# Row maxima by a transposing reduction, window copies by GpSimd, two batches in turn, and TensorE padded to 1024 instructions per head

### Which function is being tuned?

```python
xn = layernorm(x)
# attention, with learned tables for the clipped distance of two tokens (63 buckets)
attn = einsum('bhid,bhjd->bhij', q * scale, k)
attn = attn + take_along_axis(qL, idx) + swapaxes(take_along_axis(kL, idx))   # biases by distance
attn = softmax(attn, axis=-1)
out  = einsum('bhij,bhjd->bhid', attn, v)
S    = segment_sum(attn over j, by distance)        # 63 sums per row
out  = out + einsum('inbh,hnd->bhid', S, rpe_v_table)
a    = out @ w_proj.T + b_proj
# experts: softmax gate over 64, top 6 per token, at most 64 tokens per expert, SwiGLU; plus a shared expert
x = x + a + y_routed + z_shared
```

### Which lines change?

- The first pass: each of the 16 score tiles goes through one VectorE reduction with `apply_transpose`, which leaves 16 columns in `tops`; no running maximum is kept, and ScalarE no longer copies the first two tiles. One small reduction, one transpose on TensorE, a second reduction and four steps on 32 x 32 follow, and three DMAs write the rows into `Qs` in place of eight matmuls and a ScalarE copy.
- The second pass runs 6 slots behind.
- GpSimd copies the blocks of P into `WP`, in two halves, with half of the indirect DMA of `combine` between them.
- The heads alternate between two batches (`place`), so the distance table `TOE` is loaded at every second head; 4 instead of 6 of the 8 groups of the output projection run ahead of the last heads' end.
- Routing is spread over 28 heads; expert weights are loaded at heads 13, 16, 22 and 24.
- TensorE gets semaphore increments without other use (`pause`), so that a head has 1024 instructions.

```diff
+BLOCK = 1024
+PER_HEAD = 1007
+EXTRA = 9
+START = 58
+RAMP = 54
-LAG = 4
+LAG = 6
-    LISTS = 21
+    LISTS = 25
...
# VectorE, iteration
-                    if on(1) and s >= 2:
+                    if s == 0 and on(0):
+                        dve.wait_ge(s1_read, SLOTS * h + SLOTS)
+                        wait(dve, top_psum, h)
+                        dve.tensor_reduce(top[:, :], tops[:, h % 2, :, :].rearrange("p j c -> p c j"), AX.X, ALU.max).then_inc(top_ready, 1)
+                    if on(1):
                         dve.wait_ge(s1_ready, SLOTS * (h + 1) + s + 1)
-                        dst = accm[:, (c + 1) % 2, 512 * (s % 2):512 * (s % 2) + 512]
-                        dve.wait_ge(s1_read, SLOTS * (h + 1) + max(2, s - 1))
-                        dve.tensor_tensor(dst, PS[:, s % 2, :], dst, ALU.max).then_inc(s1_read, 1)
-                    if s == 0 and on(0):
-                        dve.wait_ge(accT_psum, h + 1)
+                        dve.tensor_reduce(tops[:, (h + 1) % 2, s // 2, 16 * (s % 2):16 * (s % 2) + 16],
+                                          PS[:, s % 2, :].rearrange("p (c i) -> p c i", i=TILE), AX.X, ALU.max,
+                                          apply_transpose=True).then_inc(s1_read, 1)
+                    if s == 1 and on(0):
...
-                        hstep(dve.tensor_reduce(mx[:, 0, :], MISC.rearrange("p (a b) -> p a b", a=NJ), AX.X, ALU.max), 1)
...
+                        dve.tensor_reduce(mx[:, 0, :], PS[0:TILE, 6, 0:P].rearrange("p (g j) -> p j g", g=4), AX.X, ALU.max,
+                                          negate=True).then_inc(top_read, 1)
...
# TensorE, iteration
-                    if s == 3 and on(0):
-                        pe.wait_ge(mparts_ready, h + 1)
-                        for I_ in range(NJ):
-                            ins = mm(MISC[0:3, I_ * P:(I_ + 1) * P], mparts[:, I_, :], identb[:, :], start=I_ % 4 == 0)
-                        ins.then_inc(mrow_psum, 1)
-                    if s == 0 and on(0):
-                        pe.wait_ge(s1_read, SLOTS * h + SLOTS)
+                    if s == 1 and on(0):
+                        pe.wait_ge(top_ready, h + 1)
                         misc_free(h, (dq_copied, h + 4))
-                        for I_ in range(NJ):
-                            ins = pe.transpose(MISC[:, I_ * P:(I_ + 1) * P], accm[:, c % 2, I_ * P:(I_ + 1) * P], ident[:, :])
-                        ins.then_inc(accT_psum, 1)
+                        pe.transpose(PS[0:TILE, 6, 0:P], top[:, :], ident[:, :]).then_inc(top_psum, 1)
...
+                    if s == 11 and h in (-4, -3, -2):
+                        pause(RAMP)
+                    if s >= 12 and h >= 0:
+                        spare = BLOCK - PER_HEAD - (EXTRA if j_r == 2 or h == LISTS else 0)
+                        pause(spare // 4 + (s - 12 < spare % 4))
...
# SyncE, iteration
-                if on(-1):
-                    window_in(h - 1, 0)
+                if on(-1) and fresh(h - 1):
+                    wait(sp, y_psum, h - 1)
...
+                if on(0):
+                    sp.wait_ge(mparts_ready, h + 1)
+                    for n in range(3):
+                        sp.dma_start(Qs[ROW_M + n:ROW_M + n + 1, h % RING, :].rearrange("p (c j) -> p c j", j=TILE),
+                                     mparts[:, n, :]).then_inc(mrow_in, 16)
...
# GpSimd
+            def window(h, part):
+                pool.wait_ge(s2_read, SLOTS * h + 8 * part + 8)
+                if part == 0:
+                    wait(pool, y_psum, h)
+                base = PT[:, 4 * part * (N + P):4 * part * (N + P) + SPAN]
+                src = rows(base, base.offset, [list(base.ap[0]), [N + P, 4], [1, SPAN]])
+                pool.tensor_copy(WP[:, 4 * part:4 * part + 4, :], src).then_inc(win_in[part], 1)
...
+                if 0 <= h - 1 < HEADS:
+                    window(h - 1, 0)
+                if 0 <= h - 1 - hm < tiles:
+                    combine(h - 1 - hm, 1)
+                if 0 <= h - 1 < HEADS:
+                    window(h - 1, 1)
...
# ScalarE, iteration
-                    if s < 2 and on(1):
...
-                        act.activation(accm[:, (c + 1) % 2, 512 * s:512 * s + 512], PS[:, s, :], ACT.Copy).then_inc(s1_read, 1)
-                    if s == 3 and on(0):
...
-                        act.activation(Qs[ROW_M:ROW_M + 3, h % RING, :], MISC[0:3, :], ACT.Copy).then_inc(mrow_ready, 1)
...
# the order of the heads, and the projection
+        def place(h):
+            pair, r = divmod(h, 2 * H)
+            return 2 * pair + r % 2, r // 2
-            early = G * (HEADS - H) // HEADS
+            early = G // 2
```

More of the change, by code:

```diff
@@ L131, in program @@
         PT = sb("PT", [P, TILE + NJ * N + TILE])
-        accm = sb("accm", [P, 2, N])
+        tops = sb("tops", [P, 2, NJ, TILE])
+        top = sb("top", [P, TILE])
         Qs = sb("Qs", [ROWS, RING, N], BF16)
@@ L147, in program @@
         Oev = sb("Oev", [P, 2, 256])
-        mx = sb("mx", [P, 4, NJ])
-        mparts = sb("mparts", [P, NJ, 3], BF16)
+        mx = sb("mx", [TILE, 3, TILE])
+        mparts = sb("mparts", [TILE, 3, TILE], BF16)
         rden = sb("rden", [P, 4, 2])
@@ L207, in program @@
         Z, fz = cut(PT, fz, [P, 1024])
+        XT, fz = cut(PT, fz, [P, 2, 512])
+        QF, fz = cut(PT, fz, [P, 512])
         assert fz <= TILE + NJ * N
         WTf = WT[:, :, :].rearrange("p a b -> p (a b)")
+        CT = WTf[:, 2 * N:3 * N].rearrange("p (a n) -> p a n", a=2)
         WTb = WTf.bitcast(BF16).rearrange("p (r s j n) -> p r s j n", r=3, s=4, j=NJ)
@@ L293, in program @@
             sem("s1_ready"), sem("s1_read"), sem("s2_ready"), sem("s2_read"))
-        accT_psum, mparts_ready, mrow_psum, mrow_ready = (
-            sem("accT_psum"), sem("mparts_ready"), sem("mrow_psum"), sem("mrow_ready"))
+        top_ready, top_psum, top_read, mparts_ready, mrow_in = (
+            sem("top_ready"), sem("top_psum"), sem("top_read"), sem("mparts_ready"), sem("mrow_in"))
         dq_psum, dq_copied, dq_out, dq_in = sem("dq_psum"), sem("dq_copied"), sem("dq_out"), sem("dq_in")
@@ L308, in program @@
         xb_in = [sem(f"xb_in{k}") for k in range(SETS)]
-        rel_done = sem("rel_done")
+        rel_done, paced = sem("rel_done"), sem("paced")
         y_added = sem("y_added")
@@ L326, in routing, with fresh @@
         def routing(h):
-            q, j = divmod(h + 3, 6)
+            q, j = divmod(h + 3, 7)
             return (q, j) if 0 <= q < 4 else (None, None)
+        def fresh(h):
+            return h % 2 == 0 or h == hm - 1
         def after(g, count, n=1):
@@ L437, in load_queries @@
             def load_queries(h):
-                r, b, hh = h % RING, h // H, h % H
+                (b, hh), r = place(h), h % RING
                 tok = slice(b * N, b * N + N)
@@ L458, in shear @@
                 return rows(aj_d, (3 * p + part) * P * N + TILE - 1, [[N - 1, TILE], [TILE * N, 4], [1, N]])
[L460 to L467, removed]
             def iteration(i, c, peeled):
@@ L471, in iteration @@
                 on = lambda n: (not peeled) or 0 <= c + n < HEADS
-                if on(-1):
-                    window_in(h - 1, 0)
-                    own = toe_d[bass.ds((h - 1) % H, 1), 0:SPAN, :].rearrange("a v d -> a (v d)")
+                if on(-1) and fresh(h - 1):
+                    wait(sp, y_psum, h - 1)
+                    own = toe_d[bass.ds(place(h - 1)[1], 1), 0:SPAN, :].rearrange("a v d -> a (v d)")
                     sp.dma_start(TOE[:, :, :].rearrange("p a b -> p (a b)"),
@@ L505, in iteration @@
                                  XNA[:, 4 * h:4 * h + 4, :]).then_inc(rows_out, 16)
-                if 0 <= h + 2 < 24 and (h + 2) % 6 == 0:
-                    q = (h + 2) // 6
+                if 0 <= h + 2 < 28 and (h + 2) % 7 == 0:
+                    q = (h + 2) // 7
                     sp.wait_ge(scores_ready, q + 1)
@@ L517, in iteration @@
                     sp.dma_start(aj_d[t % 2].rearrange("n p x -> p n x"), ajp[:, :, :, :].rearrange("p n j d -> p n (j d)")).then_inc(aj_out, 16)
-                if 0 <= h - (hm - SETS + 1) < SETS - 1:
-                    e = h - (hm - SETS + 1)
-                    sp.wait_ge(rows_out, ROWS_OUT)
[L522 to L525, removed]
+                if h in (13, 16):
+                    sp.wait_ge(rows_out, 16 * (G + 3))
+                    load_w13(sp, {13: 1, 16: 2}[h])
+                    load_w2(sp, {13: 1, 16: 2}[h])
+                if h == 22:
+                    sp.wait_ge(rows_out, ROWS_OUT)
+                    sp.wait_ge(key_ready, 4)
+                    load_w13(sp, 3)
+                    load_w2(sp, 3)
+                if h == 24:
+                    sp.wait_ge(key_psum, 4)
+                    load_w13(sp, 0)
+                    load_w2(sp, 0)
                 if on(4):
@@ L605, in dispatch, with combine @@
                     ).then_inc(xb_in[k], 16)
-            def combine(n):
+            def combine(n, half):
```

(77 more changed lines are left out.)

33 lines of the change are left out of this document (8 added, 25 removed).

### What does the profiler show before the change?

The page is one execution under the profiler, slowest core; times in us unless marked ns, Lnnn a source line. Parts: engine busy times, 40 slices in busy tenths (PEclk is TensorE's granted clock), DMA queues, the critical chain, the costliest instruction groups (busy, mean ns, idle before and its releaser), DMA issues.

```text
span 1713.9 us, 76370 instructions
## 1 busy us (share of the span) xinstructions
PE 1451.0 (85%) x33658; PEld 1000.1 (58%) x33658; DVE 1061.0 (62%) x2333; ACT 920.5 (54%) x1600; POOL 439.2 (26%) x424
## 2 busy tenths in 40 slices
PE   3783688888888888799989888999998888899987
PEld 2441355555556566566658656666666655666666
DVE  6683577676667766766654456666655555666662
ACT  2242265556556555466651356666666555666664
POOL 3452111111011110111234123333333223333331
PEclk9896598899899989999995699999999999999999
DMA  3545466666566656666765467778767767777863
GB/s 85 159 146 152 146 209 211 198 212 209 189 199 204 195 180 196 191 212 214 239 209 155 127 195 229 235 222 247 235 207 214 207 186 213 214 221 220 234 177 125
DMA packets 232917, 335.02 MB, mean 195 GB/s; under 512 B 29937, under 2 KB 151018, under 8 KB 232587
## 3 DMA queue, kind: packets, MB, share of 16 engines
q1 hardware_dynamic: 221114, 323.30, 60.6%
q0 software_dynamic: 11472, 6.83, 2.9%
HBM read 169.52 MB, written 112.89 MB: 165 GB/s over the span
## 4 chain that ended last, share of the span: by engine, by line
PE 58%; DVE 19%; issue 11%; ACT 7%; DMA 2%; SPq 2%; POOL 0%; another core or an unknown queue 0%; ACTq 0%; DVEq 0%; POOLq 0%
PE PS L667 48%; DVE accm L1374 5%; PE PS L912 4%; PE PS L881 4%; DVE mx L1382 4%; ACT Qs L1088 3%; DVE dq_s L1411 2%; ACT PT L1062 2%; SPq L410 1%; DVE KT L1312 1%; ACT dq_e L1092 1%; PE PS L900 1%; DMA dq_s<-dq_d 1%; DVE mparts L1385 1%; DVE mparts L1387 1%
## 5 line engine op out<-in xcount | busy, mean ns | idle before, releaser
L667 PE MATMUL PS<-Qs,Ks 79*32 79x512 bf16 (+31 forms) x11904 | 709.7, 328 | 98.8 <-DVE accm L1374 55.0
L1062 ACT ACTIVATE PT<-PS 128x512 f32<-128x512 f32 x1024 | 584.8, 598 | 374.8 <-PE PS L667 369.0
L1374 DVE TENSOR_TENSOR accm<-PS,accm 128x512 f32<-128x512 f32 x896 | 593.6, 686 | 300.2 <-PE PS L667 283.8
L667 PEld LDWEIGHTS PS<-Qs,Ks 79*32 79x32 bf16 (+1 forms) x11904 | 334.4, 99 | 302.2 <-DVE accm L1374 73.4
L667 PE MATMUL PS<-PT,Vst 128*9 128x256 f32 (+7 forms) x7552 | 348.7, 290 | 5.6 <-issue 5.0
L626 POOL CAST ajp<-dq_s 128x508 bf16<-128x508 f32 x128 | 78.3, 612 | 926.4 <-DVE dq_s L1411 925.2
L667 PE MATMUL PS<-WT,eye 96*32 96x96 bf16 (+2 forms) x4352 | 308.7, 210 | 4.1 <-issue 4.1
L667 PEld LDWEIGHTS PS<-PT,Vst 128*9 128x9 f32 x7552 | 188.1, 92 | 72.1 <-issue 27.0
L667 PEld LDWEIGHTS PS<-WT,eye 96*32 96x32 bf16 x4352 | 191.8, 100 | 26.3 <-issue 10.0
L1382 DVE TENSOR_REDUCE mx<-PS 128x8 f32<-128x1024 f32 x64 | 78.4, 1225 | 130.6 <-PE PS L881 123.5
L628 POOL TENSOR_TENSOR ajp<-dq_s,ajp 128x508 bf16<-128x508 f32 x128 | 150.2, 1173 | 10.4
(11 more groups left out here) (204 smaller groups left out, 1260.1 us busy)
## 6 DMA issues: line engine op xcount, KB each, us to landing
aj_d<-ajp SPq DMA_DIRECT2D x64, 768.0 KB
WT<-aj_d SPq DMA_DIRECT2D x192, 256.0 KB
WP<-PT SPq DMA_DIRECT2D x128, 384.0 KB, 3.6
TOE<-toe_d SPq DMA_DIRECT2D x64, 768.0 KB
dq_d<-dq_e SPq DMA_DIRECT2D x64, 512.0 KB
dq_s<-dq_d SPq DMA_DIRECT2D x64, 512.0 KB, 5.5
q_stack<-PT SPq DMA_DIRECT2D x24, 256.0 KB, 2.5
Qs<-q_stack SPq DMA_DIRECT2D x64, 96.0 KB
```

Source lines behind the costliest of these rows:

```text
L667: return pe.matmul(o, l, r, start=start, stop=stop, skip_group_check=True)
L1062: act.activation(PT[:, TILE + N * J + 512 * half:TILE + N * J + 512 * half + 512], PS[:, 2 + u % 2, :], ACT.Exp).then_inc(s2_read, 1)
L1374: dve.tensor_tensor(dst, PS[:, s % 2, :], dst, ALU.max).then_inc(s1_read, 1)
```

### How fast was the old version?

| | |
|---|---|
| time, median of 3 | 1715.77 us (1710.82 to 1719.41) |
| profiled execution | 1715.73 us; span 1713.9 us |
| granted TensorE clock, mean | 0.912 |
| TensorE matmul (PE) | busy 1451.0 us (85%), 33658 instructions |
| TensorE weight load (PEld) | busy 1000.1 us (58%), 33658 |
| VectorE (DVE) | busy 1061.0 us (62%), 2333 |
| ScalarE (ACT) | busy 920.5 us (54%), 1600 |
| GpSimd (POOL) | busy 439.2 us (26%), 424 |
| DMA | 335.02 MB, mean 195 GB/s |
| chain that ended last | PE 58%, DVE 19%, issue 11%, ACT 7% |

### What happened to the run time?

Run time went down by 10.7%.

The changed kernel takes 1534.07 us, the median of 4 runs (1525.19 to 1540.07), against 1717.59 us (1710.82 to 1720.59) for the kernel before: a ratio of 0.8932, 95% interval 0.8871 to 0.8993. The profiled execution took 1540.07 us, its span is 1538.3 us. Some executions of a kernel ran more than 1.5% above its fastest, at a lower granted clock; the medians given for the experiments leave these out.

What follows compares the result with a forecast made beforehand. TensorE was taken to bound the loop over heads; 82 us from the later 34 heads and 87 from the first 30, less about 10 given back, turn 1716 into about 1557 us; predicted 1560, range 1490 to 1665.

Steps and rivals of the forecast that it cites:

- the heads with routing: First 30 heads, where the maximum's chain and routing collide: 1.7 us of work and 1.2 idle go per head, 87 us.
- the later ones: Later 34 heads: 1.7 us of TensorE work and 0.7 us of idle time go per head, 82 us.
- about 10 given back: The padding and two more projection groups at the end cost about 10 us of the gain.
- TensorE's work: Per head, seven of eight transposes (1.06 us) and eight matmuls on the parts (0.66 us) leave TensorE: 1.7 us.
- The maximum's own waits: Part of TensorE's idle time is the maximum's chain, 5.3 us to the second pass; 0.7 us idle goes per later head.
- 0.7 us for a transposing reduction: VectorE takes 16 such reductions per head, 11.2 us, some 14.5 us per head in all, still under TensorE.
- The rival of half rate: Transposing fp32 reductions at half rate make VectorE the bound at 25.7 us per head, about 1915 us; slower overall given 0.09.
- The maximum off the path: The maximum's new chain goes over a DMA; with two more slots of lag it was expected off the path.
- The padding: TensorE's filler increments, with two more projection groups at the end, were to give back about 10 us.
- The window copies by GpSimd: Window copies leave the DMA queues for GpSimd, which has room (92.35 of 300 us busy); no time credited.

### Why was the prediction right in its time and wrong in its cause?

The prediction was 1560 us, 1490 to 1665, faster; measured were 1534.07 us. Its terms for the stages were near: 87 us for the heads with routing (92.9 measured, 29 intervals), 82 for the later ones (75.2 measured, 33 intervals), about 10 given back (the tail from the last head's maximum to the end grew from 37.8 to 45.7 us). The expert stage's 12 us were not in the sum. That the terms came out so near is luck: they were reckoned for the maxima alone, and the maxima alone brought nothing.

The main cause of the outcome: TensorE bounds the loop of heads (busy 284 of 300 us late in the run), and the change took from it both work and waits, which pay in full only together. At the same granted clock a late head has 1.0 us of work less (busy 18.6 to 17.6 us); the other parts keep away the stalls, above all for instructions and for VectorE, that would have eaten this gain. With the maxima undone and no padding the kernel took 1683 us, with the new maxima 1604, with the padding as well 1534.

Point by point:

- *TensorE's work.* The prediction took seven transposes and eight matmuls per head off, 1.7 us, which makes 17.6 us busy. Measured: 17.7 late in the run. The number was met, but not by the work alone: in heads that ran at a granted clock of 1.00 before and after, busy time fell by 1.0 us, from 18.6 to 17.6. The rest came with the clock, which was 0.97 late in the run before and 1.00 after.
- *The maximum's own waits.* The prediction took 0.7 us of idle time off a late head. TensorE's waits for the maximum fell by 35 us over the run (45.2 to 10.2), 0.5 per head. Near.
- *VectorE.* It estimated 0.7 us for a transposing reduction and 14.5 us per head; measured 698 ns and 14.1 us (226.50 us over 16.05 heads). The rival of half rate is ruled out: 128 x 512 f32 from PSUM took 698 ns with the transpose, 685 for the plain maximum before. The Trainium skill, Vector Engine (DVE) Microarchitecture Reference, section The reshape front-end and per-opcode configuration, has the transpose sustain one element per cycle per lane; the 698 ns here, 13 more than without a transpose, fit that.
- *The maximum off the path.* Right for the full change: TensorE waits 4.6 us in all for the rows that come by DMA. It hangs on the lag: with 4 slots it waited 112.3 us for them and the kernel took 1781 us, a time in which waits for instructions have a part too.
- *The cause of the gain.* This is the step that failed: the sum credited the whole gain to the maxima. The maxima and the lag alone, with nearly all else as in the kernel before, took 1735.7 us, 1 to 3% more than the kernel before; with the padding 1705.
- *The padding,* which the prediction had as a cost, is worth 70 us: without it 1604 us. With the same count shifted by 128 instructions the kernel took 1721 us, with a hole of 1.3 to 2.7 us in 32 of the 33 late heads, and 58 of its 60 stalls over 1.2 us ended 1.0 to 1.6 us after 16 KB of instructions had landed. Seventeen fillers per head keep the ends of the instruction blocks where few such stalls show.
- *The window copies by GpSimd,* given no time in the sum, are worth some 60 us; with the copies as DMAs in SyncE's queue the kernel took 1595 us, with the DMAs issued by GpSimd 1594. So it is the traffic (50 MB over the run: 311 against 261 MB).
- *The spreading of the routing,* not in the sum, is worth 62 us. The prediction saw VectorE under TensorE's time on average; what counts is a piece of 0.74 us in a slot in which VectorE also has to free a bank of scores and take the distance terms.
- *The order of the heads and the weights* are worth about 10 us each at most, within overlapping intervals.

The single costs (70, 61, 62, 10, 11, and 79 for the maxima without padding) add to more than the 183 us gained. They overlap. The granted clock differs with them: its lower level held for 84 us of the heads in the changed kernel, for 170 without the padding, for 264 with the maxima alone, for 151 before. How much of each cost is the stall and how much the clock beside it was not separated.

So the time was met with one term too large (what the maxima bring alone) and three missing ones. The early heads' clock was in the rows of before, 0.91, and was not asked after; nor were the waits for nothing named, 48.5 us before.

### What carries over to other kernels?

When an engine bounds a loop at 90%, work taken from it becomes time only if the next waits are gone too: undo each part of a change alone, and try the main part alone, before a gain is put down to it. Compare busy times at the same granted clock. In a long unrolled instruction stream look for waits that name no releaser, at a place that drifts from iteration to iteration, and hold their ends against the landings of the instruction packets; a constant count of instructions per iteration pins them, and the offset has to be chosen as well, since a wrong one cost 187 us here, as much as the whole change brought. Small pieces of side work go into slots in which the engine has nothing else that frees a buffer.

### What did the runs show of the hardware?

- A reduction over 128 x 512 f32 in PSUM with `apply_transpose` took 698 ns; the plain maximum of the tile with a running one, which also writes 512 columns, took 685.
- A stall of TensorE for instructions ended 1.0 to 1.6 us after the 16 KB packet had landed. With such a stall in nearly every late head (the padding shifted by 128) the granted clock was 0.71 to 0.92 in 26 of 33 late heads and 1.00 in 7; in the changed kernel it was 1.00 in 29.
- 128 more semaphore increments at TensorE's start moved the first head's maximum by 8.8 us (198.2 to 207.0). The 58 that stand there in the changed kernel show no cost (198.1 without them): TensorE waits 20.9 us there for its first operand. Seventeen per head in the loop cost nothing that can be seen: the fastest late heads take 17.9 to 18.6 us without them, 18.2 to 18.4 with them.
